# SyncE's last ten tile issues wait for the landing of the tile three places ahead

### What is the reference?

```python
# adj: 5120 x 5120 float32, sparse in value but stored dense; x: 5120 x 64
h = jnp.maximum(_layernorm(x, axis=-1), 0.0)
# first layer, in _L0_gnn_ref
u = par_u[0] * par_u[1] * (diag_u[:, None] * ego_u @ W_u) + ego_u
i = par_i[0] * par_i[1] * (diag_i[:, None] * ego_i @ W_i) + ego_i
e = jnp.concatenate([u, i], axis=0)
h = adj @ (adj.T @ e)
out = (h - mu) * jax.lax.rsqrt(var + LN_EPS) * ln_gamma + ln_beta + res
x = x + out
# second layer: a pruned hypergraph convolution over adj; where no edge
# survives the thresholds it adds zero
x = x + _L1_gnn_ref(...)
```

### What was edited?

Each of the last ten issues waits, behind the old wait for its buffer, for one more semaphore: that of the landing of the tile three places ahead in the order of loading.

```diff
+GATHER_AT, NEAR = UNITS.index((len(PANELS) - 2, 6 * OB, OB)), 3
...
         at_least(sp, tile_used, used)
+        if u >= GATHER_AT:
+            near_slot, _, near_nth, _ = PLACES[u - NEAR]
+            sp.wait_ge(loaded[near_nth][near_slot], LOADED_AT[u - NEAR])
         slab, b = first // OB, first % OB
         sp.dma_start(tile(u), o.slab_v[slab][panel][:, b:b + n, :]).then_inc(loaded[nth][slot], 16)
```

### Where does the old version spend its time?

One profiled execution on the slowest core, in us unless ns is written; L12 is line 12 of the kernel. 1 busy time (PEld: TensorE's weight loads), 2 busy tenths in 40 slices (PEclk: granted clock), 3 DMA queues, 4 the chain that ended last, 5 costly groups with the idle time before them and its releaser, 6 DMA issues.

```text
span 335.9 us, 3352 instructions; the slowest of 8 cores (332.0 to 335.9 us)
## 1 busy us (share of the span) xinstructions
PE 267.1 (80%) x1431; PEld 125.4 (37%) x1431; DVE 74.5 (22%) x149; ACT 43.0 (13%) x99; POOL 2.5 (1%) x15
## 2 busy tenths in 40 slices
PE   0579899988998767589877767998665999999980
PEld 0436444444433222163322213432221345548760
DVE  4631776617042000000700000042000004100012
ACT  1204211103300000060000003300000232000020
POOL 2000000000000000000000000000000000000000
PEclk9999999999999979979999989999999799999995
DMA  7999999999999999999999999999999999999500
GB/s 195 339 344 332 330 334 344 341 347 344 331 349 343 344 337 354 339 349 338 346 346 341 351 339 351 334 354 341 353 338 337 340 337 350 329 339 324 197 5 25
DMA packets 9811, 106.74 MB, mean 318 GB/s; under 512 B 1088, under 2 KB 2368, under 8 KB 4544
## 3 DMA queue, kind: packets, MB, share of 16 engines
q1 hardware_dynamic: 9792, 106.49, 93.1%
HBM read 106.32 MB, written 0.16 MB: 317 GB/s over the span
## 4 chain that ended last, share of the span: by engine, by line
DMA 49%; PE 40%; DVE 4%; ACT 4%; issue 1%; SPq 0%; DVEq 0%; ACTq 0%
DMA own_ring<-slab 47%; PE ps L1921 28%; PE ps L1908 4%; PE ps L1898 3%; ACT own_turned L1726 3%; DMA own_x<-x_turned 3%; DVE own_emb L1813 1%; DVE own_h L1811 1%; PE ps L1949 1%; PE ps L2001 1%; PE ps L1935 1%; ACT own_wide L1734 0%; PE ps L1889 0%; PE ps L1961 0%; DVE own_rest L1880 0%
## 5 line engine op out<-in xcount | busy, mean ns | idle before, releaser
L1921 PE MATMUL ps<-own_ring,own_emb 128*64 128x512 f32 (+1 forms) x880 | 191.8, 575 | 37.4 <-DMA own_ring<-slab 31.9
L1921 PEld LDWEIGHTS ps<-own_ring,own_emb 128*64 128x64 f32 x880 | 65.9, 140 | 142.5 <-issue 89.5
L1908 PE MATMUL ps<-own_ident,own_ring 128*128 128x128 f32 x200 | 32.1, 306 | 21.0 <-DMA own_ring<-slab 14.8
L1781 DVE COPY own_edge<-ps 128x512 f32<-128x512 f32 (+2 forms) x7 | 3.8, 539 | 200.1 <-PE ps L1935 175.6
L1908 PEld LDWEIGHTS ps<-own_ident,own_ring 128*128 128x128 f32 x200 | 23.7, 153 | 32.7 <-issue 13.0
L1726 ACT ACTIVATE own_turned<-ps 128x512 f32<-128x512 f32 (+1 forms) x55 | 28.3, 556 | 26.1 <-PE ps L1908 26.1
L1734 ACT ACTIVATE own_wide<-ps 128x512 f32<-128x512 f32 (+1 forms) x7 | 3.8, 538 | 206.4 <-PE ps L1921 206.4
L1833 DVE TENSOR_REDUCE own_greatest<-own_turned 128x1 f32<-128x5120 f32 x5 | 27.4, 5478 | 5.4 <-ACT own_turned L1726 5.4
L1949 PE MATMUL ps<-own_turned,own_edge 128*64 128x320 f32 x152 | 26.5, 434 | 0.0
L1949 PEld LDWEIGHTS ps<-own_turned,own_edge 128*64 128x64 f32 x152 | 12.8, 137 | 12.6 <-issue 8.4
L1898 PEld LDWEIGHTS ps<-own_small,own_h_t 64*128 64x128 f32 x80 | 10.5, 205 | 6.8 <-issue 6.8
(11 more groups left out here) (52 smaller groups left out, 47.4 us busy)
## 6 DMA issues: line engine op xcount, KB each, us to landing
own_ring<-slab SPq DMA_DIRECT2D x31, 2560.0 KB, 32.3
own_ring<-slab SPq DMA_DIRECT2D x8, 1280.0 KB, 31.8
own_ring<-slab SPq DMA_DIRECT2D x15, 640.0 KB, 26.4
own_ring<-slab SPq DMA_DIRECT2D x1, 1536.0 KB, 12.6
own_x<-x_turned SPq DMA_DIRECT2D x8, 160.0 KB, 22.2
own_ring<-slab SPq DMA_DIRECT2D x1, 1024.0 KB, 8.4
own_ring<-slab SPq DMA_DIRECT2D x1, 384.0 KB, 23.0
own_ring<-slab SPq DMA_DIRECT2D x1, 256.0 KB, 19.3
```

Source lines behind the costliest of these rows:

```text
L1908: done = nc.tensor.transpose(k.bank(TURN_BANKS[n % 2], P, m * P), tile(u)[:, at, c:c + P], o.ident[:])
L1921: done = nc.tensor.matmul(k.bank(PANEL_BANK[panel], cols, rows=slice(D * half, D * half + D)), o.emb[:, b, :], tile(u)[:, at, q * cols:(q ...
```

### How fast was the old version?

| | |
|---|---|
| median of 3 runs | 335.81 us (335.71 to 336.51) |
| the profiled execution | 337.74 us, span 335.9 us (core 4, the slowest) |
| spans of cores 0 to 7 | 332.7, 332.7, 333.1, 334.1, 335.9, 332.5, 332.0, 334.3 us |
| TensorE busy | 267.1 us (80%) |
| VectorE, ScalarE busy | 74.5 us (22%), 43.0 us (13%) |
| DMA | 106.74 MB, mean 318 GB/s; the load queue took 93.1% of 16 engines' span |
| chain that ended last | DMA 49%, TensorE 40% |
| tiles of 2560 KB, x31 | 32.3 us from issue to landing |
| tiles of 640 KB, x15 | 26.4 us from issue to landing |

### What was predicted before the run?

TensorE was taken as nearly the only limit on core 4, the longest, with SyncE's deep tile queue sharing the tail. Saving one 0.5 us wait gave 335.8 - 0.5 = 335.3 us; forecast 335.2 us, range 333.4 to 337.2.

### Did it help?

Change in run time: -0.78%.

| | before | changed |
|---|---|---|
| median of 10 runs | 336.29 us (335.56 to 337.74) | 333.81 us (332.7 to 335.3) |
| ratio of the times | | 0.9922 (0.9900 to 0.9943) |
| span of the slowest core in the profile | 335.9 us (core 4) | 332.2 us (core 1; core 0: 332.1) |
| issue of the store, mean and latest of 8 cores | 327.4, 330.0 us | 328.2, 329.6 us |
| issue of the store to the end of SyncE's last instruction, 8 cores | 5.79 to 6.27 us | 2.53 to 2.58 us |

The kernel is 2.5 us faster.

What follows compares the result with a forecast made beforehand.

Steps and rivals of the forecast that it cites:

- The sum itself: End of the kernel: core 4's TensorE saves its one 0.5 us wait for a landing, so 335.8 - 0.5 = 335.3 us.
- The change removes no byte and no instruction of compute: Last ten tiles (5.9 MB): bytes and compute stay; three tiles in flight replace some 23 us of transfers.
- The average transfer engine should not run dry: Last ten tiles: three 640 KB tiles in flight are 6.1 us of work at 324 GB/s, far more than one issue takes.
- The laggards get the bandwidth that the others give up: Stream's end: held-back fast transfer engines yield bandwidth; the tile of 316.8 us lands some 2 us earlier, core 7 saves 1-2 us.
- The case for slower: Last ten tiles: fast transfer engines idle, 10% of 18.2 us is lost, TensorE starves; about 337.6 us; chance of slower 0.22.

Runs made afterwards that it cites:

- the second: The unedited changed kernel run again beside the kernel before on one chip: 334.77 us (10 runs) against 336.19 us (21 runs), ratio 0.9957.

### Why was the prediction right and wrong?

**The time lay inside the range, the likeliest case did not come.** 335.2 us was forecast (333.4 to 337.2), with 0.42 on a change within 0.3%; the median was 333.81 us against 336.29, 0.8% faster, which had a chance of 0.36. The range held by luck: the time moved by two larger terms of opposite sign, one of which the prediction never named. The sum itself gave 335.3 us (335.8 - 0.5) and the forecast 335.2, a tenth that changes nothing.

**The main cause: SyncE's code fetch.** The kernel ends with a branch of every engine past the second layer's code. Before the change SyncE stood at that branch for 3.39 to 3.88 us, 3.6 on the mean core, behind everything else; its code packet, as far as times tell whose it is, came 0.65 to 0.80 us after the branch. With ten more wait instructions in SyncE's stream a fetch of 8 KB comes about when the last tile is issued, 12.1 to 13.0 us ahead of the branch, and the branch takes 0.52 us; 0.38 us just ahead of the branch go too. From the store's issue to the end it is 2.5 us in place of 6.0. With ten waits that hold nothing back the kernel took 332.2 us, against 336.2 for the kernel before on the same chip; with five, 333.7; with the queue kept short for eight of the ten tiles but no added instruction, 337.4. The Trainium skill, "Runtime: NRT & Kernel Launch", section "Instruction fetch mechanics", says that a taken branch to code outside the window of instructions at hand has to fetch its target before the engine goes on. The trace agrees: 3.4 us and more on SyncE without an early fetch. The same section has fetches in blocks of 16 KiB; SyncE's lone packet here was 8 KB, and the measurement holds.

**"The change removes no byte and no instruction of compute" was true and stopped too early.** The step that failed is the list of what the change adds: it weighed the ten waits by when they are met, and gave no price to their being instructions. The gap was in the trace of before, on core 4: the store was issued at 329.97 us and landed 1.8 us later, at 331.8, yet the span was 335.9 us. Four microseconds with nothing busy on the longest core should have been asked about. What stood there was the fetch, and the ten instructions took 3.5 us of it away.

**"The average transfer engine should not run dry" was wrong.** Three tiles in flight were reckoned at 6.1 us of work. But a gated tile is issued when the third ahead has landed, so at that moment only two are in flight, and a tile has landed only when its last transfer engine is done. The engines that were ahead ran out of work: from 295 to 300 us the DMA share fell from 1.01 to 0.67 on the mean core, to 0.43 on core 0. There the last tile was issued at 318.36 us and landed 3.4 us later, at 321.8; before it was issued at 298.75 and landed 20.4 us later, at 319.2. On the mean core it landed at 319.2 us before the change, and at 318.1 and 318.7 with ten and with five added waits that hold nothing back; with a short queue it landed at 320.0 to 320.4 in three profiles.

**"The laggards get the bandwidth that the others give up" was not seen.** The prediction hoped that transfer engines which lag would take over bandwidth from the others. The gain that it drew from this, 0.5 us on TensorE's path and 1 to 2 us on cores that wait for landings, had the wrong sign: the short queue alone made the kernel 0.6% slower (0.3 to 0.9). The products' waits for landings did not fall: over eight cores they were 23.4 us before, and 39.4 and 25.7 us in two profiles of the changed kernel.

**The case for slower had the mechanism.** The prediction's strongest rival said that with three tiles in flight fast engines idle and TensorE starves, and named a loss of 1.8 us, 337.6 us in all. The short queue without added instructions took 337.4 us, 1.2 us more than the kernel before beside it, with eight of the ten tiles gated; with all ten gated the loss was 2.6 us by the medians. What the rival lacked was the other term.

**The sum.** The store-to-end time fell by 6.01 - 2.56 = 3.5 us (means of eight cores). Against it stands the short queue: 1.2 us with eight tiles gated, 2.6 us with ten (the changed kernel against the one whose ten waits hold nothing back, of which there are 4 runs), or 2.0 us on the mean core. That leaves 0.9 to 2.3 us, where 2.5 us were measured in the first comparison and 1.4 us in the second. So the short queue's cost is known in sign, and only roughly in size.

What stays open: none, five and ten added instructions move the fetch, the delay of 0.38 us and the stall in step, but waits were the only instructions that were added, and what makes the early fetch bring in the branch's target was not tried. That the short queue costs time because its transfer engines drain is read from the traces alone.

### What carries over to other kernels?

Look at the time between the last busy instruction or landing and the end of the span, and ask what each engine's sequencer does in it. A kernel that ends with a jump can gain or lose microseconds by the mere number of instructions ahead of it, so any edit that adds or drops waits should be run beside one that adds as many waits that are met already. Before gating a deep queue by landings, count what is still queued when the gate first bites: the drain before the gate opens can cost more than the order gives back.

### What did the runs show of the hardware that was not expected?

- The same branch took 0.52 us on SyncE with its fetch done early, 1.04 to 1.44 us with the fetch 0.54 to 0.23 us ahead (five added waits that hold nothing back), and 3.39 to 3.88 us with the fetch behind it; the other four engines took 0.44 to 0.59 us in every kernel.
- From the fetch's packet to the instruction that SyncE branched to it was 1.5 to 1.8 us with the fetch just ahead of the branch (those five waits, eight cores; on core 0 328.50 to 330.07 us), but 2.6 to 3.2 us with it behind (before; on core 0 329.77 to 332.36 us, if the last of the five packets is SyncE's). No run here says why.
- In the kernels with no or five added instructions one step of SyncE from an instruction to the next took 0.37 to 0.38 us longer than in the others, and the place of that step moved by as many instructions as were added.
- Two to three tiles of 640 KB in flight did not keep 16 DMA engines busy over the gate's opening, though three are 6.1 us of work by the rate before, and the gated ones took 4.6 to 8.2 us to land (core 0).
- Busy did not mean equally fast: from 305 to 310 us, over eight cores, the DMA share was 0.98 to 1.00 in all six profiles, but they moved 329 to 343 GB/s with the deep queue, and 282 to 300 with the short one.
